# First layer's transposed scores: one head to a 32-row tile, two row groups at a time, one exponential over two banks

## The chip, the cores and the metric

The kernel runs on all eight cores of one Trainium2 chip. Each core gets all 32 batches of the activations (rotated so that its own four come first), computes the first layer on all of them, because that layer's quantisation needs a maximum over the whole tensor, and the later stages on its own four. There is no exchange between cores. The metric is the device time of the slowest core in microseconds (us). A core has five engines, each with its own queue in program order: PE (matrix products, with its weight loads shown as PEld), DVE (vector), ACT (scalar and exponential), POOL, and SP, which here issues transfers only. They meet through semaphores.

## The reference, cut to what matters

```python
x   = x + xattn0(layernorm(x), ctx, ctx)        # 16 heads of 8 columns, biases
x   = x + ffn0(layernorm(x))                    # fake-quantised by one scale over the whole tensor
x   = x + xattn1(layernorm(x), ctx, ctx)        # with a mask, no q/k bias
out = x + moe(layernorm(x))                     # 16 experts, top 4, one shared

def xattn0(q, k, v):
    qh, kh, vh = heads(q @ Wq.T + bq), heads(k @ Wk.T + bk), heads(v @ Wv.T + bv)
    p = softmax(qh @ kh.T / sqrt(8))            # 32 batches x 16 heads x 128 x 128
    return merge(p @ vh) @ Wo.T + bo
```

x and ctx are 32 x 128 x 128 in float32.

## The kernel before, in words

**The first layer is a software pipeline** over 32 batches, one step `s` each, with the order of every engine written out by hand (line 230 on). In a step, batch `s` gets its plain scores, batch `t = s-3` its transposed scores and exponentials, batch `o = s-4` its product with V, and batch `o-1` its output projection.

- **Plain scores** `scores(b, half)` (L582) put eight heads into two banks of PSUM, two matrices of 32 rows at a time in two row groups of the array, and DVE takes the row maxima of those 1,024 columns (`maxima`, L975). Both halves use banks 0 and 1, so a half is written only when the maxima of the half before are taken.
- **Maxima** are turned (`turn_maxima`, L613, PE), scaled and kept by ACT (`keep_maxima`, L824, tile MT), and stored by a transfer on ACT's own queue as a row of the operand of the transposed scores (`store_maxima`, L831), so that the exponential gets scores less their maximum.
- **Transposed scores** `scores_T(b, g)` (L601) are computed four heads to a product: 97 rows, which are 3 x 32 rows of high and low halves of K (tile KPB) and one row for the maxima, against QDW, in which the four heads' rows of Q stand block by block in 512 columns with zeros elsewhere. There are four such products for a batch, alternating between banks 2 and 3, and after each one exponential over 512 columns (`probs`, L818, tile PT).
- **The product with V** `product_v` (L628) uses four column groups. ACT keeps it (`keep_out_T`, L837, tile OT), PE turns it (`turn_out`, L640), DVE inverts the denominators (L953) and scales (L960), PE turns it again (`turn_normed`, L650), ACT keeps it (`keep_out_F`, L842), PE projects it (`project_out`, L654), and DVE adds it to x (L983).
- **Pieces.** For every chunk of four batches, K, V, the turned normed x (XT) and Q are made once, each in one step, by the list `PIECES`: products L549, L554, L545, L558 into bank 5, kept by ACT, and for K and Q a low half by DVE (`make_low`, L936). A piece waits until bank 5 is kept and its low half made. DVE also spreads K over four heads for the plain scores (`spread_k`, L946).
- **Transfers.** SP stores K's and Q's halves to scratch in HBM and loads them back as the operands of the transposed scores, two slots taken in turn.

The second layer (four batches) uses the same functions in another order, with a mask added by a product before each transposed score. The feed-forward and the expert stage come after each layer.

## Time and profile before

| | |
|---|---|
| device time, median of 3 runs (lowest, highest) | 289.74 us (288.99, 294.91) |
| profiled execution, slowest core (core 1), as the page gives it | span 288.9 us |
| spans of the eight cores in it | 285.5 to 288.9 us |
| granted TensorE clock in the page's slices | nine tenths or more of full speed in all 40 |
| busy share: PE, DVE, ACT, POOL | 93%, 77%, 64%, 55% |
| first layer's first plain scores; first product of V in the step after the last plain scores | 14.82 us; 152.70 us |

The page has no other time for the profiled execution than its span, which lies 0.84 us under the median. A row of a timeline has the start in us, the length in us, engine, line and operation, out<-in with partitions, shapes and count, and in brackets how long the engine was idle before it and who released it. Merged rows carry a count, and PE's lengths include the pipeline's drain, so costs on PE are best read from start to start.

### The profile page before, as it was taken

What the parts mean: (1) busy time and instruction counts of PE and PEld (TensorE: products, weight loads), DVE (VectorE), ACT (ScalarE), POOL (GpSimd) and SP (SyncE); (2) the same over time, 40 slices, a digit from 0 to 9 for tenths busy, and PEclk for the clock granted to TensorE, in tenths of its full rate; (3) what the DMA queues carried; (4) which work ended last, traced back from release to release, by engine and by line L of the source; (5) the groups of instructions that cost most, each with busy time, mean ns of one, the idle gap of its engine ahead of it and who ended that gap; (6) DMA issues with size and microseconds to landing.
All of it is one profiled execution on the core that took longest, in us unless ns stands there. A gap on an engine that the chain in (4) does not pass through costs nothing. (4 is left out here: it accounts for less than half of the span.)

```text
span 288.9 us, 6991 instructions; the slowest of 8 cores (285.5 to 288.9 us)
## 1 busy us (share of the span) xinstructions
PE 269.6 (93%) x2476; PEld 161.7 (56%) x2476; DVE 223.2 (77%) x467; ACT 185.9 (64%) x397; POOL 160.2 (55%) x220
## 2 busy tenths in 40 slices
PE   8998989999999999999999988889899898999995
PEld 8765545655555564564645784238773357644442
DVE  3685978988999989898898865999759316778673
ACT  6326677877878777877878547994231673546653
POOL 9169726069688896999192514983055002107761
PEclk9999999999999999999999999999999999999999
DMA  6656585546556455574420000000003000000000
GB/s 166 193 109 149 153 214 123 176 117 179 169 147 190 132 153 160 144 215 123 119 57 5 2 2 0 1 0 3 0 2 110 1 2 2 0 1 1 2 0 36
DMA packets 26004, 24.27 MB, mean 84 GB/s; under 512 B 4145, under 2 KB 23794, under 8 KB 25970
## 3 DMA queue, kind: packets, MB, share of 16 engines
q1 hardware_dynamic: 21072, 18.91, 23.9%
q0 software_dynamic: 1008, 3.34, 4.2%
q10 hardware_dynamic: 3890, 1.57, 2.3%
q8 instruction: 20, 0.33, 0.5%
q14 instruction: 14, 0.11, 0.1%
HBM read 16.33 MB, written 7.34 MB: 82 GB/s over the span
## 5 line engine op out<-in xcount | busy, mean ns | idle before, releaser
L975 DVE TENSOR_REDUCE M<-PS 128x8 bf16<-128x1024 f32 x72 | 87.5, 1221 | 15.5 <-PE PS L582 14.6
L818 ACT ACTIVATE PT<-PS 128x512 f32<-128x512 f32 x144 | 82.7, 594 | 16.1 <-PE PS L601 13.8
L601 PE MATMUL PS<-QDW,KPB 97*128 97x512 f16 x144 | 47.6, 381 | 2.6 <-DMA QDW<-MT 2.1
L1168 PE MATMUL PS<-onesf 128*128 128x128 f32 x332 | 46.9, 291 | 1.4 <-DVE onesf L1156 1.1
L1168 PEld LDWEIGHTS PS<-onesf 128*128 128x128 f32 x332 | 43.2, 204 | 4.0 <-issue 2.8
L628 PE MATMUL PS<-PT,VR 128*25 128x128 f32 x1152 | 39.0, 275 | 0.1
L628 PEld LDWEIGHTS PS<-PT,VR 128*25 128x25 f32 x1152 | 28.7, 103 | 9.3 <-issue 8.6
L582 PE MATMUL PS<-KD,HL 32*128 32x512 f16 x144 | 27.9, 384 | 3.4 <-DVE M L975 1.8
L1624 POOL TENSOR_TENSOR HLE<-HE,HH 128x512 f16<-128x512 f32 x15 | 17.3, 1158 | 19.2 <-ACT HH L1740 19.1
L164 POOL TENSOR_TENSOR RSTD<-VAR,CONST 128x3 f32<-128x3 f32 (+2 forms) x5 | 3.9, 776 | 37.9 <-DVE VAR L159 37.0
L439 POOL TENSOR_SCALAR NWT<-STATS 128x4 f32<-128x4 f32 x14 | 2.8, 196 | 39.4 <-DVE STATS L135 39.4
L582 PEld LDWEIGHTS PS<-KD,HL 32*128 32x128 f16 x144 | 6.7, 90 | 31.5 <-DVE M L975 18.2
L837 ACT COPY OT<-PS 128x256 f32<-128x256 f32 x36 | 13.4, 373 | 14.5 <-PE PS L628 14.5
L601 PEld LDWEIGHTS PS<-QDW,KPB 97*128 97x128 f16 x144 | 15.8, 110 | 7.1 <-issue 3.1
L953 DVE RECIPROCAL REC<-PS 128x16 f32<-128x16 f32 x36 | 9.0, 249 | 12.9 <-PE PS L640 12.8
L794 ACT ACTIVATE HL<-PS,packed 128x512 f16<-128x512 f32 x17 | 11.7, 689 | 10.6 <-PE PS L549 8.6
L135 DVE BATCH_NORM_STATS2 STATS<-X 128x6 f32<-128x256 f32 x34 | 14.2, 422 | 3.8 <-DMA X<-in_x 3.8
L1537 ACT ACTIVATE SL<-PS,SWX 128x512 f32<-128x512 f32 (+1 forms) x24 | 16.7, 755 | 0.5 <-PE PS L1488 0.5
L640 PE MATMUL PS<-packed,OT 128*128 128x128 f32 x72 | 15.4, 295 | 0.2 <-ACT OT L837 0.2
L654 PEld LDWEIGHTS PS<-packed,OF 128*128 128x128 f32 x72 | 11.9, 191 | 6.4 <-issue 5.7
L1798 DVE TENSOR_TENSOR HU<-PS,SLE 128x512 f32<-128x512 f32 x17 | 11.5, 688 | 4.8 <-PE PS L1630 4.7
L440 POOL TENSOR_TENSOR NWT<-NWT,CONST 128x4 f32<-128x4 f32 x14 | 14.3, 1022 | 1.2
(223 smaller groups left out, 569.4 us busy)
## 6 DMA issues: line engine op xcount, KB each, us to landing
k_scratch<-HL SPq DMA_DIRECT2D x27, 128.0 KB, 3.0
q_scratch<-HL SPq DMA_DIRECT2D x27, 128.0 KB, 2.7
KPB<-k_scratch SPq DMA_DIRECT2D x9, 384.0 KB
QDW<-q_scratch SPq DMA_DIRECT2D x36, 96.0 KB
CX<-in_ctxT SPq DMA_DIRECT2D x9, 256.0 KB, 4.4
X<-in_x SPq DMA_DIRECT2D x6, 256.0 KB, 4.4
w_raw<-in_w POOLq DMA_DIRECT2D x6, 256.0 KB, 4.4
w_raw<-in_w POOLq DMA_DIRECT2D x3, 320.0 KB, 3.9
```

The costliest lines, as they stand in the source:

```text
L135: return nc.vector.bn_stats(STATS[:, which, b:b + 2, :].rearrange("p j s -> p (j s)"), X[:, b:b + 2, :].rearrange("p j d -> p d j"))
L440: link(nc.gpsimd.tensor_tensor(r, v, CONST[:, 1, :], ALU.pow))
L582: ins = nc.tensor.matmul(bank[at + k], HL[rows, u, q_hi, tok], KD[rows, u, :, tok], start=first, stop=True, tile_position=(rows.start, 0))
L601: nc.tensor.matmul(bank[2 + g % 2], KP[u][0:MROW + 1, g, tok], QD[u][0:MROW + 1, g, :, tok], start=first, stop=True).then_inc(st_mm, 1)
L628: ins = nc.tensor.matmul(bank[4][32 * c:32 * c + VS, half * S:(half + 1) * S], values[:, start:start + VS], PT[:, b % 2, n // HG, n % HG * ...
L640: ins = nc.tensor.transpose(bank[6][:, half * S:(half + 1) * S], OT[:, b % 2, half * S:(half + 1) * S], identf)
L818: nc.scalar.activation(PT[:, b % 2, g, :], bank[2 + g % 2], ACT.Exp, scale=SCALE).then_inc(exped, 1)
L837: nc.scalar.copy(OT[:, b % 2, :], bank[4][:, 0:2 * S]).then_inc(ot_kept, 1)
L975: nc.vector.tensor_reduce(M[:, b % 2, 2 * HG * half:2 * HG * (half + 1)], PS[:, at:at + 1024].rearrange("p (h t) -> p h t", t=S), AX.X, AL ...
L1168: nc.tensor.matmul(at, onesf[:, :], onesf[:, :], start=True, stop=True)
L1537: nc.scalar.activation(SL[0:rows, m % RING, :], bank[m % 2][0:rows, :], ACT.Silu, scale=SWX[0:rows, i:i + 1]).then_inc(silu, 1)
L1624: return engine.tensor_tensor(HL[:, j % SLOTS, :], hidden(j), HH[:, j % SLOTS, :], ALU.subtract)
```

## The change

The transposed scores of both layers take one head to a product: 24 rows of K and one row of the maxima in a 32-row group of the array against 128 columns of Q, so eight products for half a batch (a *pair* of row groups), alternating between two row groups and writing two banks, followed by one exponential over both banks. In the first layer both pairs use banks 2 and 3; in the second they take banks 2 and 3, and 0 and 1. The operand with zeros is gone, and with it its clearing by ACT and POOL; the row that multiplies the maxima is set by ACT, which fills three slots of KP. Slots for K and Q become three instead of two, K is loaded by four transfers instead of one. The lists of pieces, of statistics, and of loads move; the order of PE, ACT and DVE in a step is written anew.

```diff
-MROW = 3 * R
+MROW = 3 * DK
+RING_P = 3
-        QDW = sb("QDW", [P, 2, NG * HG * CT // 2])
-        KPB = sb("KPB", [P, 2, NG, CT], F16)
+        QP = sb("QP", [P, RING_P, HG, CT], F16)
+        KP = sb("KP", [P, RING_P, HG, CT], F16)
...
-            return [(KP[u][0:MROW, :, :], scratch.rearrange("(g r) t -> r g t", g=NG))]
+            rows = scratch.rearrange("(g h r) t -> g r h t", g=NG, h=HG)
+            return [(KP[R * g:R * g + MROW, u, :, :], rows[g]) for g in range(NG)]
...
-                PIECES = [(p - 9, 0, p) for p in range(4)]
-                PIECES += [(0, 1, V_PIECE)]
-                PIECES += [(step, 1, p) for step, p in enumerate((K_PIECE, XT_PIECE, Q_PIECE))]
-                PIECES += [(4 * c + p - 5, c, p) for c in range(2, chunks) for p in range(4)]
-                PIECES += [(4 * chunks + p - 5, chunks, p) for p in (K_PIECE, V_PIECE)]
+                PIECES = [(-9, 0, K_PIECE), (-8, 0, V_PIECE), (-7, 0, XT_PIECE), (-7, 1, K_PIECE), (-6, 0, Q_PIECE)]
+                PIECES += [(0, 1, V_PIECE), (1, 1, XT_PIECE), (1, 2, K_PIECE), (2, 2, V_PIECE), (2, 1, Q_PIECE)]
+                PIECES += [(3, 2, XT_PIECE), (4, 2, Q_PIECE)]
+                PIECES += [(4 * c + n - 7, c, p) for c in range(3, chunks)
+                           for n, p in enumerate((K_PIECE, XT_PIECE, V_PIECE, Q_PIECE))]
+                PIECES += [(4 * chunks - 7, chunks, K_PIECE), (4 * chunks - 5, chunks, V_PIECE)]
...
-                                if first and c >= 2 and s == (-3 if c == 2 else 4 * c - 7):
+                                if first and c >= 2 and s == (-4 if c == 2 else 4 * c - 9):
                                     load_ctx(c)
-                                if first and s == (0 if c == 1 else 4 * c - 4):
+                                if first and s == (4 * c - 4 if c < 2 else 4 * c - 6):
                                     store_k(c)
...
-                            if g == 0 and b == 0:
-                                pe.wait_ge(maxed, 2 * TL if first else 2 * (nb - 1))
-                            wait(pe, exped, b * NG + g - 1)
+                            if b == 0:
+                                pe.wait_ge(maxed, 2 * TL if first else 2 * (nb - 1) + pair)
+                            wait(pe, exped, 2 * b + pair if first else 2 * (b - 1) + pair + 1)
...
-                            nc.tensor.matmul(bank[2 + g % 2], KP[u][0:MROW + 1, g, tok], QD[u][0:MROW + 1, g, :, tok],
-                                             start=first, stop=True).then_inc(st_mm, 1)
+                            for h in range(HG):
+                                for k in range(2):
+                                    rows = slice(R * (2 * pair + k), R * (2 * pair + k) + MROW + 1)
+                                    ins = nc.tensor.matmul(bank[at + k][:, h * S:(h + 1) * S], KP[rows, u, h, tok],
+                                                           QP[rows, u, h, tok], start=first, stop=first or h == HG - 1,
+                                                           tile_position=(rows.start, 0))
+                            ins.then_inc(st_mm, 1)
...
-                        def probs(b, g):
-                            act.wait_ge(st_mm, b * NG + g + 1)
-                            wait(act, pv, 2 * (b - 2) + g // 2 + 1)
-                            nc.scalar.activation(PT[:, b % 2, g, :], bank[2 + g % 2], ACT.Exp, scale=SCALE).then_inc(exped, 1)
+                        def probs(b, pair):
+                            act.wait_ge(st_mm, 2 * b + pair + 1)
+                            wait(act, pv, 2 * (b - 2) + pair + 1)
+                            at = 512 * turned_bank(pair)
+                            nc.scalar.activation(PT[:, b % 2, 2 * pair:2 * pair + 2, :].rearrange("p g t -> p (g t)"),
+                                                 PS[:, at:at + 1024], ACT.Exp, scale=SCALE).then_inc(exped, 1)
...
-                            nc.scalar.activation(QDW[:, 0, :], onesf[:, 0:1].to_broadcast([P, NG * HG * CT // 2]),
-                                                 ACT.Copy, scale=0.0).then_inc(zeroed[0], 1)
+                            for u in range(RING_P):
+                                nc.scalar.activation(KP[:, u, :, :].rearrange("p h t -> p (h t)"),
+                                                     onesf[:, 0:1].to_broadcast([P, HG * CT]),
+                                                     ACT.Copy, scale=MSCALE).then_inc(rows_set, 1)
```

How the order of a step comes out is shown at three places. The first is PE, in the middle of the first layer, one step in which the XT piece is made. Before (L582 plain scores, L601 transposed scores, L628 product with V, L545 the piece):

```order
L582 MATMUL PS<-KD,HL 128x512 x2
L628 MATMUL PS<-PT,VR 25x128 x16
L613 MATMUL PS<-packedb,M 16x128
L650 MATMUL PS<-packed,OQ 128x128
L601 MATMUL PS<-QDW,KPB 128x512 x2
L582 MATMUL PS<-KD,HL 128x512 x2
L640 MATMUL PS<-packed,OT 128x128 x2
L654 MATMUL PS<-packed,OF 128x128
L601 MATMUL PS<-QDW,KPB 128x512
L545 MATMUL PS<-packed,XN 128x128 x4
L601 MATMUL PS<-QDW,KPB 128x512
```

and now, on the same engine for the same step (L577 are the plain scores, L601 the transposed ones, L630 the product with V, L642 the turn of OT, L540 the piece, L656 the projection):

```order
L577 MATMUL PS<-KD,HL 128x512 x2
L601 MATMUL PS<-QP,KP 128x128 x8
L630 MATMUL PS<-PT,VR 25x128 x16
L615 MATMUL PS<-packedb,M 16x128
L652 MATMUL PS<-packed,OQ 128x128
L577 MATMUL PS<-KD,HL 128x512 x2
L601 MATMUL PS<-QP,KP 128x128 x8
L642 MATMUL PS<-packed,OT 128x128 x2
L540 MATMUL PS<-packed,XN 128x128 x4
L656 MATMUL PS<-packed,OF 128x128
```

Each half of the transposed scores now stands right behind a half of the plain scores, and the projection behind the piece.

The second place is ACT in the same step. Before (L837 keeps OT, L824 the maxima, L842 OF, L831 is the transfer of the maxima, L818 are the exponentials, L783 keeps the piece):

```order
L837 COPY OT<-PS 128x256
L824 ACTIVATE MT<-PS 16x128
L842 COPY OF<-PS 128x128
L818 ACTIVATE PT<-PS 128x512
L831 DMA QDW<-MT 1x16x128
L818 ACTIVATE PT<-PS 128x512 x3
L783 COPY XNT<-PS 128x512
```

and now (L828 keeps OT, L823 is the transfer):

```order
L811 ACTIVATE PT<-PS 128x1024
L818 ACTIVATE MT<-PS 16x128
L833 COPY OF<-PS 128x128
L823 DMA QP<-MT 4x4x128
L828 COPY OT<-PS 128x256
L811 ACTIVATE PT<-PS 128x1024
L775 COPY XNT<-PS 128x512
```

The copy of OT went from the head of the step to behind the first exponential, the maxima, the copy of OF and the transfer.

The third place is DVE, in the step in which K is spread (once in four steps). Before:

```order
L975 TENSOR_REDUCE M<-PS 128x8
L135 BN_STATS STATS<-X 128x6
L946 TENSOR_SCALAR KD<-HL,packed 128x512 x4
L975 TENSOR_REDUCE M<-PS 128x8
L953 RECIPROCAL REC<-PS 128x16
```

and now (L955 are the maxima, L926 the spread, L916 the low half of Q):

```order
L955 TENSOR_REDUCE M<-PS 128x8
L134 BN_STATS STATS<-X 128x6
L926 TENSOR_SCALAR KD<-HL,packed 128x512 x4
L916 SCALAR_TENSOR_TENSOR HL<-PS,packed,HL 128x512
L955 TENSOR_REDUCE M<-PS 128x8
L933 RECIPROCAL REC<-PS 128x16
L940 TENSOR_TENSOR OQ<-PS,REC 128x128
L963 TENSOR_TENSOR X<-PS,X 128x128
```

The low half of Q came into the step of the spread, between the two maxima, where before it stood in a step of its own; the residual L963 now stands last, behind the scaling L940. The K piece is made in this same step now.

## Rows read from the trace of the kernel before

**Rows 1.** Timeline of PE, a Q step: start, us, line, tiles, shapes, count

```profile
93.89 1.07 PE L628 MATMUL PS<-PT,VR 128*25 128x128 f32 x32
94.78 0.22 PE L613 MATMUL PS<-packedb,M 128*16 128x128 bf16 x1
...
95.09 0.60 PE L601 MATMUL PS<-QDW,KPB 97*128 97x512 f16 x2
95.62 0.39 PE L582 MATMUL PS<-KD,HL 32*128 32x512 f16 x2
95.94 0.44 PE L640 MATMUL PS<-packed,OT 128*128 128x128 f32 x2
96.22 1.02 PE L558 MATMUL PS<-XNT,packed 128*128 128x512 f32 x2
97.08 0.38 PE L654 MATMUL PS<-packed,OF 128*128 128x128 f32 x2
97.30 0.60 PE L601 MATMUL PS<-QDW,KPB 97*128 97x512 f16 x2
```

**Rows 2.** Timeline of PE, the XT piece of the step before

```profile
92.37 0.60 PE L545 MATMUL PS<-packed,XN 128*128 128x128 f32 x4
92.80 0.38 PE L601 MATMUL PS<-QDW,KPB 97*128 97x512 f16 x1
```

**Rows 3.** Timeline of DVE, maxima, spread and a low half

```profile
89.77 1.22 DVE L975 TENSOR_REDUCE M<-PS 128x8 bf16<-128x1024 f32 x1 [0.53 <-PE PS L582]
...
92.29 1.22 DVE L975 TENSOR_REDUCE M<-PS 128x8 bf16<-128x1024 f32 x1
...
94.26 1.22 DVE L975 TENSOR_REDUCE M<-PS 128x8 bf16<-128x1024 f32 x1
...
96.06 1.23 DVE L975 TENSOR_REDUCE M<-PS 128x8 bf16<-128x1024 f32 x1
...
99.81 0.74 DVE L936 SCALAR_TENSOR_TENSOR HL<-PS,packed,HL 128x512 f16<-128x512 f32 x1
100.46 1.22 DVE L975 TENSOR_REDUCE M<-PS 128x8 bf16<-128x1024 f32 x1
```

**Rows 4.** Timeline of ACT with its queue, one early step

```profile
25.44 0.25 ACT L824 ACTIVATE MT<-PS 16x128 f16<-16x128 f32 x1
25.72 0.52 ACTq L831 DMA_DIRECT2D QDW<-MT  x1
26.29 0.69 ACT L794 ACTIVATE HL<-PS,packed 128x512 f16<-128x512 f32 x1 [0.60 <-ACT MT L824]
```

**Rows 5.** Timeline, second layer: from PE to ACT and back

```profile
218.74 0.22 PE L613 MATMUL PS<-packedb,M 128*16 128x128 bf16 x1
...
219.00 0.27 ACT L824 ACTIVATE MT<-PS 16x128 f16<-16x128 f32 x1 [1.72 <-PE PS L613]
...
239.99 0.37 ACT L837 COPY OT<-PS 128x256 f32<-128x256 f32 x1 [1.11 <-PE PS L628]
...
240.42 0.33 PE L640 MATMUL PS<-packed,OT 128*128 128x128 f32 x1 [0.23 <-ACT OT L837]
```

**Rows 6.** The page's groups (busy us, mean ns); then tile QDW's fill (ns)

```profile
L818 ACT ACTIVATE PT<-PS 128x512 f32<-128x512 f32 x144 | 82.7, 594 | 16.1 <-PE PS L601 13.8
...
L582 PEld LDWEIGHTS PS<-KD,HL 32*128 32x128 f16 x144 | 6.7, 90 | 31.5 <-DVE M L975 18.2
...
L850 ACT ACTIVATE QDW<-onesf x1: 3599/3599/3599, 3.6 to 3.6; 128x4096 f32<-128x4096 f32 x1
```

**Rows 7.** Timeline of PE: two waits, and the starts of steps 8 and 24

```profile
27.62 0.38 PE L601 MATMUL PS<-QDW,KPB 97*128 97x512 f16 x1 [0.80 <-DMA QDW<-MT]
...
41.00 0.38 PE L601 MATMUL PS<-QDW,KPB 97*128 97x512 f16 x1 [1.33 <-DMA QDW<-MT]
...
50.06 0.39 PE L582 MATMUL PS<-KD,HL 32*128 32x512 f16 x2
...
119.92 0.39 PE L582 MATMUL PS<-KD,HL 32*128 32x512 f16 x2
```

More of the change, by code:

```diff
@@ L201, in k_loads @@
         def k_loads(scratch, u):
-            return [(KP[u][0:MROW, :, :], scratch.rearrange("(g r) t -> r g t", g=NG))]
+            rows = scratch.rearrange("(g h r) t -> g r h t", g=NG, h=HG)
+            return [(KP[R * g:R * g + MROW, u, :, :], rows[g]) for g in range(NG)]
         def q_loads(scratch, u):
-            rows = scratch.rearrange("(g h r) t -> h r g t", g=NG, h=HG)
-            step = MROW // HG
-            return [(QD[u][step * h:step * (h + 1), :, h, :], rows[h]) for h in range(HG)]
+            rows = scratch.rearrange("(g h r) t -> g r h t", g=NG, h=HG)
+            return [(QP[R * g:R * g + MROW, u, :, :], rows[g]) for g in range(NG)]
         K_PIECE, V_PIECE, XT_PIECE, Q_PIECE = range(4)
         WEIGHTS_FROM = B - 1
-        LEAD = 9
+        LEAD = 12
         WARM_PIECE = 5
@@ L272, in piece_bank @@
                     return bank[6]
+                if first and (c, p) == (1, K_PIECE):
+                    return bank[7]
                 return bank[(0, 1, 6, 5)[p]] if first and c == 0 else bank[5]
@@ L276, in q_slot, with p_slot, turned_bank @@
                 return c % 2
+            def p_slot(c):
+                return c % RING_P if first else P_SLOT1
+            def turned_bank(pair):
+                return 2 if first or pair == 0 else 0
             def v_slot(c):
@@ L319, in layer @@
                 root = sem(f"own_root_{t}") if first else None
-                NPROB = (1 if first else 0) + HG
+                NPROB = (NG if first else 0) + NG
                 def wait(eng, semaphore, value):
@@ L536, in piece @@
                             out = piece_bank(c, p)
-                            if not first or n > 4:
-                                wait(pe, kept, n - 1 if first and n == 5 else n)
+                            if not first or n > 5:
+                                wait(pe, kept, n - 1 if first and n == 6 else n)
                                 wait(pe, low, sum(order[cp] < n for cp in LOWS))
@@ L566, in scores @@
                             if at < 4:
-                                wait(pe, maxed, 2 * b + half - (1 if b < TL else 0))
+                                wait(pe, maxed, 2 * b + half - (1 if b < TL or (b, half) == (TL, 0) else 0))
                             else:
@@ L621, in product_v @@
                             for half in range(2):
-                                pe.wait_ge(exped, b * NG + 2 * half + 2)
+                                pe.wait_ge(exped, 2 * b + half + 1)
                                 for j in range(2):
@@ L660, in turn_biases @@
                             pe.wait_ge(rest_in, 16 * len(rest_loads))
+                            pe.wait_ge(low, low_order[1, K_PIECE] + 1)
                             for l in range(2):
@@ L716, in _ @@
                             for c, p in at_step.get(s, []):
-                                if c < 2 or p in (K_PIECE, Q_PIECE):
-                                    piece(c, p)
-                            if s in (-8, -7):
+                                piece(c, p)
+                            if s == -8:
                                 warm(WARM_PIECE)
@@ L732, in _ @@
                                 ffn_weights_tensor(pe)
-                            if alive(t_):
-                                scores_T(t_, 3)
-                            for c, p in at_step.get(s, []):
-                                if c >= 2 and p in (V_PIECE, XT_PIECE):
-                                    piece(c, p)
                             if s == TL - 1:
                                 warm(WARM_FIRST, bank[4][:, 3 * P:4 * P])
-                            if alive(t_ + 1):
-                                scores_T(t_ + 1, 0)
                         for s in range(START, START if first else LAST):
@@ L869, in _ @@
                                 load_x(act, 2 + X_BY_ACT.index(s))
-                            for c, p in at_step.get(s - 1, []):
-                                if c >= 2 and p in (V_PIECE, XT_PIECE):
-                                    keep_piece(c, p)
-                            if alive(o):
-                                keep_out_T(o)
+                            if alive(t_):
+                                probs(t_, 0)
                             if alive(s - 1):
@@ L892, in _ @@
                                 nc.scalar.activation(SIG[:, :], clips[:, :], ACT.Exp, scale=-1.0).then_inc(expd, 1)
[L893 to L900 removed]
+                            if alive(t_):
+                                probs(t_, 1)
+                            for c, p in at_step.get(s, []):
+                                keep_piece(c, p)
+                            if s == -5:
+                                spread_second_k()
                         for s in range(START, START if first else LAST):
@@ L1122, in build @@
         x_in = [sem(f"x_loaded{n}") for n in range(NC)]
[L1123 to L1124 removed]
+        rows_set = sem("maxima_scale_set")
         ones_set, padded, made = sem("ones_set"), sem("short_tiles_padded"), sem("bias_operands_made")
```

139 lines of the change are left out of this document (51 added, 88 removed).

## The prediction

> **What bounds the kernel now.** I read the page first (the table of shares), then the timeline of one engine at a time through a steady step of the first layer, and last the places where an engine waits for a transfer. PE is busy for 93% of the span, but a merged PE row includes its drain, so the reader should look at the starts: from 93.89 to 97.83 (97.30 and the 0.53 of the pair before) each PE row begins where the one before lets it, and none has an idle time in brackets [rows 1]. DVE in the same steps has one: 0.53 us before the maxima at 89.77, for which PE was late [rows 3]. So PE's own work sets the step, and DVE stands close behind it. Sixteen steps, 8 to 24, take 119.92 - 50.06 = 69.86 us [rows 7], 17.46 us for every four, in which one each of the K, V, XT and Q pieces is made.
>
> **What PE's work costs.** Two transposed products take 0.53 us from start to start, two plain scores, which run side by side in two row groups, 0.32 [rows 1]. The difference, 0.21, is a stream of 512 columns; the rest of the 0.32, 0.11, is the price of going from one division of the array to another. A batch has four transposed products: 0.84 us a step.
>
> **The new transposed scores.** Eight products of 128 columns for a half, in two row groups; I call the time of a half X. Nothing in the trace has this shape. From below: if both groups stream side by side and every weight load is hidden, X is eight quarter-streams in two lanes, 0.21. The nearest row is the product with V: 16 products, with 32 records of loads and streams, in 0.89 [rows 1], 28 ns a record, so there loads of other column groups are hidden. From above: a load row of 32 rows has 90 ns [rows 6]; unhidden ahead of each of four rounds it adds 0.36 to 0.21, X = 0.57; and with one product at a time, 8 x (0.09 + 0.05) = 1.1. I take 0.30, near the product with V, with something for loads. PE's work in a step then falls by 0.84 - 0.60 = 0.24 us.
>
> TensorE: Matmul & The Clock Gate of the Trainium skill (Part 3: Packing small matmuls, The mechanism) says that a weight load overlaps running products only where their row groups differ; by that rule successive loads of one group stay open, and the sum would be that of the third rival below. Its Part 2 (Back-to-back issue gap) has about 81 ns for a load with a product of 128 columns; four rounds of that are 0.32, by which the sum would be 0.3 us higher than mine.
>
> **Where the step's end moves: the copy of OT.** This is the term that decides. In the new order ACT does the first exponential, the maxima, the copy of OF, then issues the maxima's transfer, and only then copies OT; PE's turn of OT waits for that copy, and the piece and the projection stand behind the turn on PE. A transfer issued by ACT holds up ACT's next instruction: at 25.44 the maxima are kept, the issue takes 0.52, and the next ACT work, whose input had long been there, begins 0.60 after the maxima's end [rows 4]. Before, an exponential was already running in that time; now the copy of OT is what is queued behind. From the start of plain scores(s, 0), the chain is: stream 0.21, X, change of division 0.11, product with V 0.89 [rows 1], turned maxima to ACT 0.26 [rows 5], kept 0.25, transfer 0.60 [rows 4], copy of OT 0.37, to PE 0.06 (240.36 to 240.42) [rows 5], turn 0.28, piece Q 0.86, projection 0.22, change 0.11 [rows 1]: 4.22 + X = 4.52 us. PE alone would need only 3.7 to 4.0, so PE waits. The exponential of 1,024 columns does not lengthen this: 512 columns take 0.594, 4,096 take 3.599 [rows 6], 0.84 ns a column, so 1,024 take 1.02; its input is ready about 0.2 after X, so it ends at 0.21 + X + 0.2 + 1.02 = 1.43 + X, while the turned maxima are ready at 1.47 + X. ACT saves 4 x 0.594 - 2 x 1.02 = 0.34 us a step, which is idle time there. That both halves now use the same two banks costs nothing either while the second half is issued at about 1.9 + X.
>
> The four kinds of step:
> - Q and V: 4.52 each (I price V as Q).
> - XT: its piece is 0.43 [rows 2] in place of 0.86, so 4.09.
> - K: the low half of Q now follows spread and statistics between the two maxima. Maxima, statistics and spread take 2.52 (89.77 to 92.29), a low half adds 0.65, the second maxima 1.22, to PE 0.14 (95.48 to 95.62), new scores to maxima 0.44 (95.62 to 96.06) [rows 1, 3]: 4.97, more than the chain's 4.52. Before, this low half fell in another step and DVE's idle time took it.
>
> Sum 4.52 + 4.97 + 4.09 + 4.52 = 18.10 against 17.46: +0.64 for four steps, **+2.5 us** for the sixteen. Steps without a piece have 4.52 - 0.86 = 3.66, and two passes of the maxima at 1.80 each (94.26 to 96.06) need 3.60 whatever PE does [rows 3]; I give them no term.
>
> **Start.** K and V of chunk 2, 0.86 each, move from steps 3 and 4 into steps 1 and 2, where PE waited 0.80 us for a row of maxima [rows 7] and repeated warm-up products. ACT now fills three slots, about 1.9 us each by the column price above, 5.6 in place of 3.6 us; it had no other work until the first K piece was ready, and I cost that at nothing. If that cover were gone, it would be 2.0. POOL loses its clearing. I take **-1.5 us**; bounds 0 and -3.9 (both pieces, and the waits of 0.80 and 1.33 [rows 7] gone). The maxima's transfer is still issued three steps ahead of its use.
>
> **Moved transfers.** SP's context load now stands behind the four K loads, which wait for K's stores; it is also issued earlier by as many steps as its piece moved. Lower bound 0, upper bound +1 us a K step, in all 6; I take 0, as it has two steps to land.
>
> **Second layer.** Four batches, each with 0.34 us less on ACT (1.4 in all), but now four changes of division a batch between mask products and 32-row products: 16 x 0.11 = 1.8 on PE, less 4 x 0.24 = 1.0 of streaming. Between -1.4 and +0.8; I take 0.
>
> **Sum.** -1.5 + 2.5 = +1.0 on the profiled span of 288.9, which lies 0.84 under the median of 289.74: **290.7 us**, no change that can be told. What a measurement of this kernel tells from no change is about 2%, 5.8 us: faster is under 283.9, slower over 295.5.
>
> **Rivals.**
> 1. *DVE becomes the bound, PE's relief counts.* The transfer's issue does not hold the copy of OT (only [rows 4] speaks for it, an early step). Then the chain is 3.62 + X = 3.92 for Q and V, XT is held by the maxima at 3.60, K stays 4.97: 16.41, -1.05 for four steps, -4.2 in sixteen; some of the same in steps 4 to 7 and 24 to 27, -1. With the start: 289.7 - 4.2 - 1 - 1.5 = 283.0. For it: DVE's wait of 0.53 [rows 3] shows what there is to gain. Against: ACT's queue runs in order. Chance 0.17.
> 2. *The same gain, smaller:* the copy is held, but X is at 0.21 and the start gains its 3.9. Then -0.09 on three of four steps, 289.7 + 1.5 - 3.9 = 287.3. It is inside the forecast.
> 3. *Weight loads of one row group are not hidden (slower).* Place: L601 in every step; it decides from X of about 0.5. With X = 0.57 the Q, V and XT steps grow by 0.27 each, 0.81 for four, 3.2 in sixteen, about 1.6 more in the other twelve: 295.5; with X = 1.1 three times that, 305. Speaks for it: four rounds alternate over two groups only, while V's products alternate over four. Chance 0.20 (half of it over 295.5).
> 4. *The change does not do what it says*: an exponential over two banks costs two of one, 1.19. The chain then follows it, +0.13 on some 25 steps: 294. Chance 0.05.
> 5. *The context load comes late* and K steps stretch by up to 1 us each: 296.7. Chance 0.08.
>
> The forecast with its own small doubts has 0.50. Range 283 to 298: it leaves out the far ends of rivals 1 and 3. Faster: most of rival 1 and a little of 2, 0.17. Slower: half of rival 3, most of 5, and a copy of OT that is held longer than I think, 0.25. Same: 0.58.
>
> **What would show each step.** In the new timeline: from plain scores at the head of a step to the product with V is 0.32 + X. ACT's copy of OT begins 0.60 after the kept maxima's end, and PE's turn of OT is released by it, with an idle time of about half a microsecond. K steps last about 5.0 with no idle DVE, Q and V about 4.5, XT about 4.1. The exponential is one row of 1.02. The start of step 8 comes 1 to 2 us earlier than 50.06. I am wrong if PE shows no wait for OT, if X is far from 0.3, or if K's product waits for the context.

## The result, and the profile after

The changed kernel takes **323.78 us** (321.90 to 327.19), against 289.74 before: 1.118 times as long, 95% interval 1.111 to 1.126. The prediction was 290.7 us within 283 to 298: wrong. Medians here are of all runs of a kernel; the ratios, all to the kernel before, leave out runs in which one die was disturbed.

The profiled execution (core 2) spans 321.1 us, 32.2 more than before. The page's clock row, one digit for each fortieth of the span, granted TensorE clock in tenths:

```profile
PEclk9975995699959959959999999999999999999999
```

has seven places at 5 to 7 where before had none. So the trace was read in stretches, from the starts of PE's plain scores:

| stretch | before | after | difference |
|---|---|---|---|
| up to step 8 | 50.06 | 61.38 | +11.3 |
| steps 8 to 24 | 69.86 | 89.11 (to 150.49) | +19.3 |
| behind step 24 | 169.0 | 170.6 | +1.6 |

**An undisturbed stretch is what was forecast.** Timeline of PE, a V step's end, then the head of a Q step (start, length, line, tiles, count, [idle, releaser]):

```profile
101.80 0.44 PE L642 MATMUL PS<-packed,OT 128*128 128x128 f32 x2 [0.62 <-ACT OT L828]
102.07 1.06 PE L549 MATMUL PS<-packed,CX 128*128 128x128 f32 x8
102.96 0.39 PE L656 MATMUL PS<-packed,OF 128*128 128x128 f32 x2
103.28 0.39 PE L577 MATMUL PS<-KD,HL 32*128 32x512 f16 x2
103.51 0.39 PE L601 MATMUL PS<-QP,KP 25*128 25x128 f16 x8
103.83 1.08 PE L630 MATMUL PS<-PT,VR 128*25 128x128 f32 x32
```

The eight products take 0.32 from start to start (forecast 0.30), and there is no price for changing from the plain scores to them (0.23 for two, forecast 0.32). PE waits 0.62 for the copy of OT. ACT in that Q step shows why, and the exponential of 1.02:

```profile
103.94 1.02 ACT L811 ACTIVATE PT<-PS 128x1024 f32<-128x1024 f32 x1 [0.15 <-PE PS L601]
105.00 0.27 ACT L818 ACTIVATE MT<-PS 16x128 f16<-16x128 f32 x1
105.23 0.27 ACT L833 COPY OF<-PS 128x128 f32<-128x128 f32 x1
105.30 0.56 ACTq L823 DMA_DIRECT2D QP<-MT  x1
105.95 0.37 ACT L828 COPY OT<-PS 128x256 f32<-128x256 f32 x1 [0.45 <-issue]
```

Steps 9 to 12 begin at 65.91, 71.03, 75.14, 79.70, step 13 at 84.24: K 5.12, XT 4.11, V 4.56, Q 4.54, together 18.33 (forecast 18.10, before 17.46). That is 3.5 us in steps 8 to 24.

**Three K steps are not.** Steps 13, 17 and 21 with the XT step behind them take 14.3 to 14.7 in place of 9.2: 15.8 us in all. PE, step 17:

```profile
110.91 0.44 PE L642 MATMUL PS<-packed,OT 128*128 128x128 f32 x2 [0.62 <-ACT OT L828]
114.41 2.05 PE L544 MATMUL PS<-CX,packed 128*128 128x512 f32 x2 [3.06 <-issue]
116.25 0.64 PE L656 MATMUL PS<-packed,OF 128*128 128x128 f32 x2
116.82 0.61 PE L577 MATMUL PS<-KD,HL 32*128 32x512 f16 x2
```

K's product is 3.06 late (3.75 and 3.43 in the other two; 0.34 in step 9), and then runs at half the clock: 1.84 to the next start in place of 0.93. DVE in the same step: the spread merged, the low half behind it, and one row from inside the spread:

```profile
109.81 3.84 DVE L926 TENSOR_SCALAR KD<-HL,packed 128x512 f16<-128x512 f16 x4
113.57 0.74 DVE L916 SCALAR_TENSOR_TENSOR HL<-PS,packed,HL 128x512 f16<-128x512 f32 x1
...
110.06 1.12 DVE L926 TENSOR_SCALAR KD<-HL,packed 128x512 f16<-128x512 f16 x1
```

The spreads of this step by their line (shortest, median, longest in ns, first and last start):

```profile
L926 DVE TENSOR_SCALAR KD<-HL,packed x4: 335/733/2281, 109.8 to 113.3; 128x512 f16<-128x512 f16 x4
```

And POOL beside it:

```profile
109.93 1.11 POOL L480 CAST experts_hi<-w_raw 128x1024 f16<-128x1024 f32 x1
111.12 2.12 POOL L482 TENSOR_TENSOR experts_lo<-w_raw,experts_hi 128x1024 f16<-128x1024 f32 x1
```

The four spreads take 3.84 together, where 1.13 is usual (step 9, in rows of 0.35 that overlap). No wait is shown: the rows themselves are long. The one at 110.06 ends at 111.18, just behind POOL's CAST (111.04); the next, 2.28 long, gives way to the last at 113.3, just behind POOL's TENSOR_TENSOR (113.24). In step 13 it is the same, DVE's third row against POOL's second:

```profile
87.96 2.52 DVE L926 TENSOR_SCALAR KD<-HL,packed 128x512 f16<-128x512 f16 x1
...
87.97 2.36 POOL L482 TENSOR_TENSOR experts_lo<-w_raw,experts_hi 128x1152 f16<-128x1152 f32 x1
```

The longest row is 2.52 on each of the eight cores. The low half of Q stands behind the spread on DVE, and K's product waits for it, since a piece begins only when the low half of the piece before is made. SBUF — State Buffer of the Trainium skill (SBUF: two separate sides) says that DVE's fast two-port instructions and POOL share a port pair, locked for a whole instruction, so that the other blocks fully. These rows agree: the spread, f16 from and to SBUF, is held to the end of POOL's instruction, 2.52 us beside 2.36.

What changed between the two kernels is when POOL gets there. Its chain of work (normalise two chunks, add the bias, split the weights) is released by DVE's statistics. The chain's first row in one cycle of four steps, before:

```profile
77.01 0.19 POOL L439 TENSOR_SCALAR NWT<-STATS 128x4 f32<-128x4 f32 x1 [1.52 <-DVE STATS L135]
```

and now:

```profile
98.90 0.19 POOL L443 TENSOR_SCALAR NWT<-STATS 128x4 f32<-128x4 f32 x1 [7.09 <-DVE STATS L134]
```

Before, it started 14.2 us ahead of the spread (at 91.25) and needed 14.2 to the end of its split (91.25). Now it starts 10.9 ahead (spread at 109.81) and needs 14.3 (to 113.24).

**The start.** PE, step 1, and the K step 5:

```profile
18.11 0.22 PE L615 MATMUL PS<-packedb,M 128*16 128x128 bf16 x1 [0.73 <-DVE M L955]
20.73 1.08 PE L540 MATMUL PS<-packed,XN 128*128 128x128 f32 x4 [0.41 <-POOL XN L451]
22.49 2.08 PE L544 MATMUL PS<-CX,packed 128*128 128x512 f32 x2 [0.68 <-ACT XNT L775]
...
46.50 1.10 PE L544 MATMUL PS<-CX,packed 128*128 128x512 f32 x2 [1.38 <-DMA CX<-in_ctxT]
```

Behind each of these groups the clock falls. Windows (from and to, length, PE busy, granted clock, transfer share, GB/s):

```profile
20.70:33.30 12.60, 11.19 (x42) 0.61 0.50 136
47.00:61.00 14.00, 13.72 (x131) 0.52 0.57 155
```

Before, 14 to 50 us had 1.00 throughout. Of the 11.3 us, 5.9 are lost by the head of step 3 (33.81 against 27.93), the rest behind it.

### The profile page after: what moved, and what is told of

The parts are those of the page before. It is cut to its first block and busy times, and to the rows that moved or that the text cites. A ratio compares the mean times of both kernels' runs of the same rounds, so it can differ in the third digit from the quotient of the medians.

```text
span 321.1 us, 7702 instructions; the slowest of 8 cores (313.4 to 321.1 us)
## 1 busy us (share of the span) xinstructions
PE 272.5 (85%) x2892; PEld 175.8 (55%) x2892; DVE 236.5 (74%) x467; ACT 187.8 (58%) x327; POOL 153.5 (48%) x217
## 5 line engine op out<-in xcount | busy, mean ns | idle before, releaser
L955 DVE TENSOR_REDUCE M<-PS 128x8 bf16<-128x1024 f32 x72 | 87.4, 1221 | 22.8 <-PE PS L577 21.2
L811 ACT ACTIVATE PT<-PS 128x1024 f32<-128x1024 f32 x72 | 73.8, 1027 | 15.1 <-PE PS L601 14.4
L630 PE MATMUL PS<-PT,VR 128*25 128x128 f32 x1152 | 42.4, 291 | 0.0
L630 PEld LDWEIGHTS PS<-PT,VR 128*25 128x25 f32 x1152 | 30.9, 110 | 5.3 <-issue 1.0
L642 PE MATMUL PS<-packed,OT 128*128 128x128 f32 x72 | 16.2, 307 | 18.1 <-ACT OT L828 17.9
L577 PE MATMUL PS<-KD,HL 32*128 32x512 f16 x144 | 29.9, 412 | 1.4 <-ACT HL L786 0.8
L601 PE MATMUL PS<-QP,KP 25*128 25x128 f16 x576 | 29.7, 224 | 0.8 <-ACT PT L811 0.8
L601 PEld LDWEIGHTS PS<-QP,KP 25*128 25x128 f16 x576 | 21.9, 97 | 13.6 <-issue 4.9
L544 PE MATMUL PS<-CX,packed 128*128 128x512 f32 x18 | 13.5, 844 | 13.0 <-issue 10.9
L828 ACT COPY OT<-PS 128x256 f32<-128x256 f32 x36 | 13.4, 373 | 14.9 <-issue 12.1
L642 PEld LDWEIGHTS PS<-packed,OT 128*128 128x128 f32 x72 | 7.5, 144 | 24.1 <-ACT OT L828 23.9
L963 DVE TENSOR_TENSOR X<-PS,X 128x128 f32<-128x128 f32 x36 | 10.4, 288 | 12.8 <-PE PS L656 12.8
L926 DVE TENSOR_SCALAR KD<-HL,packed 128x512 f16<-128x512 f16 x32 | 18.2, 630 | 0.0
L656 PEld LDWEIGHTS PS<-packed,OF 128*128 128x128 f32 x72 | 13.1, 211 | 8.3 <-issue 6.9
L818 ACT ACTIVATE MT<-PS 16x128 f16<-16x128 f32 x36 | 9.6, 266 | 13.0 <-PE PS L615 12.1
```

The lines of the kernel that those rows point to most:

```text
L544: ins = nc.tensor.matmul(out[:, :], WK[:, weights, :], CX[:, u, :], start=True, stop=True)
L577: ins = nc.tensor.matmul(bank[at + k], HL[rows, u, q_hi, tok], KD[rows, u, :, tok], start=first, stop=True, tile_position=(rows.start, 0))
L601: ins = nc.tensor.matmul(bank[at + k][:, h * S:(h + 1) * S], KP[rows, u, h, tok], QP[rows, u, h, tok], start=first, stop=first or h == HG - 1,
L630: ins = nc.tensor.matmul(bank[4][32 * c:32 * c + VS, half * S:(half + 1) * S], values[:, start:start + VS], PT[:, b % 2, n // HG, n % HG * ...
L642: ins = nc.tensor.transpose(bank[6][:, half * S:(half + 1) * S], OT[:, b % 2, half * S:(half + 1) * S], identf)
L811: nc.scalar.activation(PT[:, b % 2, 2 * pair:2 * pair + 2, :].rearrange("p g t -> p (g t)"), PS[:, at:at + 1024], ACT.Exp, scale=SCALE).th ...
```

## The experiments

Theory A: POOL's long instructions hold DVE's spread, because the change moved the input statistics (LEAD from 9 to 12, one of the "lists of statistics"): those of a chunk are now complete two steps ahead of the next spread in place of three, so POOL's chain of normalisations, bias and weight splitting reaches the splitting when the spread comes. The held spread makes K's product late, and the clock falls behind the wait. The waits of step 1 and of step 5 do the same in the start. Rival R: the new order of the K step alone. Rival C: the clock falls, or the start is long, for another reason. Rival G: the change also dropped a wait of POOL for DVE's spread (`spread_done` in step 4c - 2, ahead of bias and splitting), and POOL's normalisations stand four steps earlier in its list.

**Statistics one step earlier in the cycle** (`e1`).

```diff
-        LEAD = 12
+        LEAD = 13
-    ... b - 10 if b < 3 * CB else b - LEAD
+    ... b - 10 if b < 3 * CB else b - 12 if b < 4 * CB else b - LEAD
```

> The changed kernel with one list put back in phase: DVE's statistics of the input, from the fifth chunk on, one step earlier in the cycle of four (the change had moved them), so POOL's chain of normalisations, bias and weight splitting starts about 4.5 us earlier against DVE's spread of K. Theory A (POOL's long instructions hold the spread: rows of 2.3 to 2.5 us in place of 0.35, then K's product waits 3.1 to 3.8 us, then the clock is at its lower level): no spread row over 0.6 us in steps 13, 17 and 21, K steps of about 5.1 us, no clock loss there, steps 8 to 24 take about 73 to 74 us in place of 89.1, total about 306 to 309. Rival R (the new order itself, the low half behind the spread and K's product behind that half, makes the late product): the three waits stay at over 3 us, total within 3 us of 323.

308.96 us, 1.065 (1.060 to 1.070), as expected. All the spreads on the profiled core (count, shortest, median, longest in ns, first and last start):

```profile
L926 DVE TENSOR_SCALAR KD<-HL,packed x32: 279/347/402, 11.1 to 172.9; 128x512 f16<-128x512 f16 x32
```

No hold is left (at most 0.42 us on any of the eight cores), K's products of steps 13 and 17 wait 0.39 and 0.34, steps 9 to 13 take 18.33 again, and the sixteen from step 8 take 73.4 in place of 89.1. POOL's chain now starts 14.4 us ahead of the spread of step 13 (72.89 to 87.31). The total is 14.8 us lower (15.4 by the ratios), by one list. Rival R falls, and rival G with it: POOL's dropped wait and its earlier normalisations are still as the change left them.

**The kernel before, with its statistics one step later** (`e2`).

```diff
-        LEAD = 9
+        LEAD = 8
```

> The kernel before with only its input statistics one step later in the cycle of four, so that POOL's bias and weight splitting fall on the spread of K. Theory A: spread rows of 1 to 2.4 us appear in two to four of the steps 13, 17, 21 and 25, each making DVE 2 to 4 us late, of which PE's 0.5 us of slack takes a little: total 5 to 14 us over the kernel before, 294 to 304. Rival R (only the new order is to blame): spread rows as before, total within 2 us of the kernel before.

312.82 us, 1.080 (1.074 to 1.086): 22 us slower than before by moving a DVE instruction of 0.42 us; more than expected. DVE, POOL and PE of its step 13:

```profile
72.18 4.78 DVE L946 TENSOR_SCALAR KD<-HL,packed 128x512 f16<-128x512 f16 x4
...
72.89 1.21 POOL L476 CAST experts_hi<-w_raw 128x1152 f16<-128x1152 f32 x1
74.18 2.36 POOL L478 TENSOR_TENSOR experts_lo<-w_raw,experts_hi 128x1152 f16<-128x1152 f32 x1
...
78.15 0.61 PE L582 MATMUL PS<-KD,HL 32*128 32x512 f16 x2 [4.04 <-DVE M L975]
```

The hold appears in steps 13, 17, 21 and 25 (4.78, 3.90, 4.18, 3.84), and the clock is at 0.65 behind the first (78 to 90). The expectation left the clock out. So the hold belongs to the phase between POOL and DVE, not to the new form of the scores. POOL's wait for the spread, which this kernel still has, doesn't prevent it, as it only keeps the chain behind the spread of the cycle before.

**Warm-up products in the wait** (`e3`).

```diff
+    if s in (13, 17, 21):
+        warm(10, bank[4][:, 3 * P:4 * P])
     for c, p in at_step.get(s, []):
         piece(c, p)
```

> The changed kernel with ten warm-up products (about 2.9 us) on PE ahead of K's product in steps 13, 17 and 21, where it waits 3.1 to 3.8 us. It separates the wait itself from the clock behind it. If the wait lowers the clock (theory A's second part): the granted clock stays at its upper level behind the three waits, K's product takes 0.86 in place of 1.84 us, the step after 4.1 in place of 5.3, about 1.7 to 2.2 us less for each, total 5 to 6 us under the changed kernel; the waits for the low half remain. If the clock has another cause (rival C): no change, or up to 1 us slower where a core has no wait in one of the steps.

321.80 us (319.15 to 325.51), 2.0 less in the median, inside the spread of the runs; 5 to 6 were expected. In the three places the second part of the theory holds: the windows of the profiled core (4) around them,

```profile
84.00:95.00 11.00, 8.31 (x112) 1.00 0.42 111
107.00:116.00 9.00, 7.60 (x106) 1.00 0.38 107
127.00:137.00 10.00, 7.65 (x92) 1.00 0.33 95
```

against 0.64 to 0.66 behind the three waits of the changed kernel (89 to 98, 111 to 121, 135 to 145), and the step behind takes 4.11 (89.99 to 94.10). But this core then waited 1.89 for the context in step 25, and the clock fell there instead; the other cores span 310.8 to 317.5. The total follows the slowest core.

**Warm-up products in the start** (`e4`).

```diff
-    if 0 <= s < TL and s != 1:
+    if 0 <= s < TL:
         warm(WARM_FILL, bank[4][:, 3 * P:4 * P])
...
     for c, p in at_step.get(s, []):
+        if s == 1:
+            warm(2, bank[4][:, 3 * P:4 * P])
         piece(c, p)
```

> The changed kernel with seven more warm-up products (2.0 us) in step 1: three behind its first plain scores, two ahead of each of its two pieces, where PE waits 0.73, 0.41 and 0.68 us. If these waits cost the clock from 20 to 33 us (theory A, start): the clock stays at its upper level there, step 3 starts at 28 to 29.5 in place of 33.8, and the context load for the K piece of step 5, which came 1.4 us late, may no longer be late, which would save the second stretch at the lower clock (47 to 61 us) too: total 5 to 11 us under the changed kernel. If the start is set by chains of other engines (rival C): total 0 to 2 us over the changed kernel.

322.16 us, 1.111 (1.106 to 1.116), not the 5 to 11 less that were expected. Windows, and K's product of step 5:

```profile
20.70:33.30 12.60, 11.39 (x86) 1.00 0.59 166
46.00:61.00 15.00, 14.72 (x131) 0.50 0.41 103
```

```profile
45.38 2.05 PE L544 MATMUL PS<-CX,packed 128*128 128x512 f32 x2 [4.08 <-DMA CX<-in_ctxT]
```

The clock stays up and step 3 starts at 30.00 in place of 33.81, near what was expected. The gain is then waited away: the context lands when it lands, and step 8 starts at 61.42, without the edit at 61.38. Rival C falls for the clock, but what the total gains is set by the next late thing.

**The context of chunk 3 earlier** (`e5`).

```diff
-    if first and c >= 2 and s == (-4 if c == 2 else 4 * c - 9):
+    if first and c >= 2 and s == (-4 if c == 2 else 1 if c == 3 else 4 * c - 9):
         load_ctx(c)
```

> The changed kernel with one transfer moved on SP's queue: the context of chunk 3 is loaded in step 1 in place of step 3, where it stands behind the low half of Q and the four loads of K. In the changed kernel it is issued at 38.7 us and lands at 46.5, 1.4 us after PE could begin K's product of step 5; the clock is at its lower level from 47 to 61 us behind that wait. Theory A2 (this wait costs itself and the clock behind it): the product of step 5 starts at about 45, the stretch behind it stays at the upper level, total 6 to 8 us under the changed kernel, 315 to 318; the three late steps 13, 17 and 21 stay. Rival (the transfers are crowded there, so that another one comes late in its place, the projected x or Q's rows): total within 2 us of the changed kernel, with a new wait for a transfer on PE or DVE before 50 us.

323.07 us, 1.107 (1.102 to 1.112), where 315 to 318 were expected. The place behaves as expected: no wait, the clock at 1.00 from 46 to 63, step 8 at 54.84 in place of 61.38. Most of those 6.5 us are lost again on the slowest core. Behind the late product of step 13 its clock stays low for 17 us (85 to 102), and the context of step 25 comes 1.06 late. Seven of eight cores span 309.5 to 314.6.

**The three together** (`e6`): `e1`, `e4`, and every context load from chunk 3 on three steps earlier, not before step 1.

> The changed kernel with three causes taken away together: input statistics one step earlier (no hold of the spread by POOL), seven more warm-up products in step 1 (the clock from 20 to 33 us), and every context load from the fourth chunk on three steps earlier (chunk 3 in step 1). Step 1 with warm-ups alone gained nothing in the total because PE then waited 4.1 us for the context; together they should add up: step 3 at 30 us, K's product of step 5 at about 41.5, step 8 at about 52, then 18.3 us for every four steps, step 24 at about 125, and 170.6 behind it as in the changed kernel: total 294 to 298. If something else is late in the start: 300 to 306.

301.02 us, 1.041 (1.034 to 1.047). By the ratios, alone they gave 15.4, 2.2 and 3.2 us; together 22.6. The interval of the changed kernel is itself 2.2 us to either side, so the totals don't show that the repairs help each other. The starts of step 8 do: 61.42 with `e4`, 54.84 with `e5`, 51.28 with all three, against 61.38. On core 0 step 24 starts at 124.65, 73.4 for the sixteen, and that core spans 295.4, as forecast. Two cores (297.9 and 298.9) have a clock of 0.983; on the slowest it is at 0.50 from 165 to 170, at the end of the layer. That is one part of what the expectation missed. The other is that the device time of a run lies about 1.8 us above the span of its slowest core (300.75 for 298.9 here), in every kernel.

**The copy of OT ahead of the transfer** (`e7`), on top of the three.

```diff
-    if alive(s - 1):
-        store_maxima(s - 1)
     if alive(o):
         keep_out_T(o)
+    if alive(s - 1):
+        store_maxima(s - 1)
```

> The kernel with the three causes away and one exchange on ACT: the copy of OT ahead of the issue of the maxima's transfer. It takes the held copy (PE waits 0.62 us for it in every step but K's) away, but the issue then stands ahead of the second exponential. Theory of the prediction: PE's wait of 0.62 goes; ACT, with two exponentials of 1.02, maxima, two copies, the hold and a piece of 0.6 to 0.7, then needs about 4.1 us a step, so Q and V steps take 4.1 to 4.2 in place of 4.55: total 2 to 4 us under the kernel with the three causes away. If the hold of ACT were no cost (rival 1 of the prediction) the wait would stay or another of the same size take its place: within 1 us.

301.44 us, 1.040 (1.036 to 1.044): no gain in the total, but the step is shorter. PE and ACT of a V step:

```profile
66.37 0.54 ACTq L825 DMA_DIRECT2D QP<-MT  x1
66.44 0.38 ACT L830 COPY OT<-PS 128x256 f32<-128x256 f32 x1
66.88 0.44 PE L642 MATMUL PS<-packed,OT 128*128 128x128 f32 x2
67.02 1.02 ACT L813 ACTIVATE PT<-PS 128x1024 f32<-128x1024 f32 x1 [0.19 <-PE PS L601]
```

The wait of 0.62 is gone: the transfer's issue now lies beside the copy and the exponential waits for PE. Steps 8 to 11 of core 4 take 3.99, 5.12, 3.59 and 4.03, 16.7 in place of 18.3. My 4.1 to 4.2 for ACT as the bound was wrong. But with shorter steps the spread of step 13 comes 12.8 us behind the start of POOL's chain (61.51 to 74.34 on core 0), and the chain needs 14.6 to the end of its split (76.10). So it runs into the spread again:

```profile
77.88 2.04 PE L544 MATMUL PS<-CX,packed 128*128 128x512 f32 x2 [2.54 <-issue]
```

with the four spreads at 2.79 (74.34 to 77.13) beside POOL's TENSOR_TENSOR of 2.37 (73.73 to 76.10). The spans go from 289.6 to 299.3, by how often and with what clock a core is hit.

**The maxima's transfer on SP** (`e8`): its issue taken out of ACT's list and put at the end of SP's step, on top of the three.

> The kernel with the three causes away, and the maxima's transfer issued by SP in place of ACT, at the end of SP's work of the same step: neither the copy of OT nor the second exponential is held. By the prediction's chain: Q and V steps 3.9 to 4.0, XT steps 3.6 to 3.7, K steps still 5.1 (DVE), 16.6 us for every four against 18.3: total 5 to 9 us under the kernel with the three causes away, 286 to 291. Rival: SP's queue, which waits for the low halves and for K's stores to land, makes the row of maxima late, and PE's transposed scores wait for it: steps of 4.5 us or more stay.

308.22 us, 1.059 (1.050 to 1.068). The rival came: on the profiled core PE waits 3.57 for the row of maxima in the start,

```profile
42.59 0.61 PE L606 MATMUL PS<-QP,KP 25*128 25x128 f16 x8 [3.57 <-DMA QP<-MT]
```

since SP issues it behind K's and Q's loads. The steady steps are 4.0, 5.1, 3.6 and 4.0, as in `e7`, and the hold comes back too (2.54 in step 13).

**POOL's splitting in quarters** (`e9`), on the changed kernel, nothing moved.

```diff
-    nc.gpsimd.tensor_copy(hi[:, cols], w_raw[:, cols]).then_inc(w_split, 1)
+    for part in parts:                  # four quarters of cols
+        ins = nc.gpsimd.tensor_copy(hi[:, part], w_raw[:, part])
+    ins.then_inc(w_split, 1)
     ...                                 # the subtraction in the same way
```

> The changed kernel with POOL's two long instructions of the weight splitting (1.1 and 2.1 to 2.4 us) each cut into four, nothing moved. Theory A says that one spread row is held for as long as the POOL instruction that runs when it would begin: no spread row over 0.8 us, the four of a step together 2 to 3 us in place of 3.8, K's product in steps 13, 17 and 21 waits 0.5 to 2 us in place of 3.1 to 3.8, and the clock falls at most once there; total 309 to 316. If it is POOL's running as such that holds DVE, however long its instructions are, the four spreads still take 3.8 and the total stays within 3 us of 323.

325.12 us, but its runs go from 310.0 to 338.5, too far apart for a verdict. The rows say what was asked. The longest spread of the slowest core is 651 ns against 2524 (658 at most on the eight cores),

```profile
L932 DVE TENSOR_SCALAR KD<-HL,packed x32: 283/348/651, 11.6 to 187.2; 128x512 f16<-128x512 f16 x32
```

the four of step 13 together 1.94,

```profile
87.47 1.94 DVE L932 TENSOR_SCALAR KD<-HL,packed 128x512 f16<-128x512 f16 x4
```

and K's product waits 0.7 to 1.2 in steps 13 and 17. The length of POOL's instruction sets how long one row is held.

**The low half ahead of the spread** (`e12`), on the changed kernel: the two loops on DVE exchanged.

> The changed kernel with one exchange on DVE in the steps of the spread: the low half of Q, for which K's product waits, ahead of the spread in place of behind it. It tells what the change's order adds to POOL's hold. Theory A with the order as a part: K's product comes at once in every K step (no wait of 0.34 or of 3.1 to 3.8 us), but the spread is still held, the second maxima behind it are late, and PE waits for them ahead of the next plain scores, 1.5 to 2.5 us in steps 13, 17 and 21; each such step is shorter by about 1 to 2 us, total 2 to 6 us under the changed kernel. If the order is the whole cause (rival R): no wait of over 1 us is left in these steps, total 14 to 16 us under the changed kernel.

321.43 us, 1.108 (1.100 to 1.117): 2 to 3 us less, inside the intervals. K's product comes at once; the wait stands behind it, at the next plain scores (core 1):

```profile
84.35 0.61 PE L577 MATMUL PS<-KD,HL 32*128 32x512 f16 x2 [3.26 <-DVE M L955]
```

So the order chooses where PE waits; the hold is the cause.

**Short POOL instructions** (`e10`): `e7` with the quarters, and the bias in halves.

> The kernel with the three causes away and the copy of OT ahead of the maxima's transfer, in which steps of 4.0 us made the cycle of four (16.7) as short as POOL's work in it, so that the spread was held again (waits of 2.0 and 2.5 us); now with POOL's weight splitting in quarters and its bias in halves. Theory A: no spread row over 0.8 us, K's waits at most 1.5 us, the clock at its upper level from 20 to 160 us on nearly all cores, so that the slowest core takes what the undisturbed cores took, 290 to 293. Otherwise (another wait, as for the row of maxima at 44 us, lowers the clock all the same): 296 to 301.

304.81 us, 1.050 (1.042 to 1.058), where 290 to 293 were expected: not better than `e7`. The fastest core spans 288.6, but its K steps still wait 2.42 and 2.12. Four spreads in a row each meet another of POOL's short instructions. Step 13 of that core, POOL's quarters merged:

```profile
71.39 2.66 DVE L936 TENSOR_SCALAR KD<-HL,packed 128x512 f16<-128x512 f16 x4
...
70.97 2.94 POOL L489 TENSOR_TENSOR experts_lo<-w_raw,experts_hi 128x288 f16<-128x288 f32 x4
```

No row is over 0.82, and the sum is as long as in `e7`. The expectation counted the longest hold, not how many there are.

**DVE's load over two steps** (`e11`): `e10`, the low half ahead of the spread, and two of a chunk's four spreads one step earlier.

```diff
-    spread_k(c)                         # four spreads in step 4c - 3
+    spread_k(c, range(2 * (s - 4 * c + 4), 2 * (s - 4 * c + 4) + 2))   # two in 4c - 4, two in 4c - 3
```

> The kernel of short POOL instructions with DVE's load spread over two steps: the low half of Q ahead of the spread, and two of the four spreads of a chunk one step earlier, where DVE has idle time. K steps 4.5 to 4.7 us in place of 5.1, the step before 4.1 to 4.3 in place of 4.0, K's product without a wait: 0.3 us less for every four steps and fewer spreads in one place to be held: total 1 to 3 us under the kernel of short POOL instructions, 287 to 291. Rival: the step before becomes DVE's bound, no gain.

293.02 us (289.24 to 296.22), 1.004 (0.999 to 1.008). Spans are 285.3 to 290.0, the mean clock 0.987 on the slowest core and 0.999 or more on the others. PE's waits are now for DVE's maxima:

```profile
77.55 0.39 PE L585 MATMUL PS<-KD,HL 32*128 32x512 f16 x2 [1.08 <-DVE M L966]
```

Four steps take 17.6 (59.91 to 77.55 on core 1), no less than the 17.46 of before [rows 7]; a gain of 1 to 3 us over `e10` was expected and 11.8 came, most of it the clock (the total, at 287 to 291 expected, came out above). The whole loss is gone with the new scores and exponential still in, and no gain is left, as PE waits for DVE. But DVE is still held in these steps. Two spreads with POOL idle, and two beside its normalisation and bias (69.29 to 71.79):

```profile
53.13 0.61 DVE L936 TENSOR_SCALAR KD<-HL,packed 128x512 f16<-128x512 f16 x2
...
69.34 1.88 DVE L936 TENSOR_SCALAR KD<-HL,packed 128x512 f16<-128x512 f16 x2
```

The other two of this chunk take 1.21, beside the splitting (at 75.15). Steps 8 to 11 of the same core, in which no spread is held, take 16.2 together (51.49 to 67.69), 1.2 less than four steps of before. So a gain is there, and the rest of the hold takes it back; no run here has this order without a hold behind step 12.

## Why the prediction was wrong

- **The form of the scores: right.** X was 0.32 (0.30), the exponential 1.02, an undisturbed Q step 4.54 (4.52), XT 4.11 (4.09), K 5.12 (4.97), four steps 18.33 (18.10). Rivals 3 and 4 fall: of a load's 0.09 [rows 6] at most 0.03 a round stays open (0.32 less 0.21 of stream, over four rounds). TensorE: Matmul & The Clock Gate of the Trainium skill (Back-to-back issue gap) has about 81 ns for a load with a product of 128 columns; four rounds of two products side by side take 0.32, 0.08 each, and the trace agrees.
- **The copy of OT: right.** The 0.60 of [rows 4] held it in every undisturbed step: PE waited 0.62, and `e7` takes that away by an exchange on ACT.
- **A list without a term: the step that failed.** The sum gave the moved statistics no term and no reason for that, and the K step of 4.97 took the spread at its usual length; POOL's work got one sentence ("loses its clearing"). The statistics start POOL's chain, and its place in the cycle decides whether DVE is held: 15.8 us in the trace, about 15 by `e1`. The profile of before had the parts. POOL's splitting and DVE's spread in it:

```profile
89.12 2.13 POOL L478 TENSOR_TENSOR experts_lo<-w_raw,experts_hi 128x1024 f16<-128x1024 f32 x1
...
91.25 1.12 DVE L946 TENSOR_SCALAR KD<-HL,packed 128x512 f16<-128x512 f16 x4
```

  The one ends at 91.25, where the other begins: there was no room for a later start of POOL's chain. In steps 13 and 21 of before the spread even began 0.3 ahead of the split's end (73.69 and 74.02 in step 13) and took 1.35 and 1.38 in place of 1.12.
- **The context: wrong, in the bound.** Under "Moved transfers" the upper bound was +1 us a K step "in all 6" and I took 0, with two steps to land. In step 5 it was issued only at 38.69, behind the stores of Q and the four loads of K, and took 7.8 us to land (46.5). Rival 5 had the place at 1 us a step. The price was 6.5 us for that one step (`e5`).
- **The start: wrong.** I took -1.5 with bounds of 0 and -3.9; it was +11.3. Steps 1 and 2 did get the pieces, but the waits around them (0.73, 0.41, 0.68) brought the clock down for 12.6 us, and the context of step 5 cost most of the rest. With both repaired step 8 still starts 1.2 later than before (`e6`).
- **The common fault: the clock as a constant.** Before, it was at its upper level everywhere, and every term was priced at it. A late K product cost its wait and then 1.8 to 2.4 us at 1.2 in place of 2.4 GHz; the upper bounds of all waits were too small by that.
- **Behind step 24:** +1.6. Of this 0.9 lie in the last eight steps of the first layer, to which the sum gave nothing, and 0.7 behind them, within the bounds for the second layer.
- No rival was the hold by POOL. Rival 1's gain (16.41 for four steps) is nearly there in `e7` (16.7), and there in `e11` (16.2), when no spread is held.

Left open: what decides whether a given wait lowers the clock. 1.38 us did in step 5 of the changed kernel, 1.33 did not before [rows 7]. In `e7` the same wait of 2.54 in step 13 did on core 0 and did not on core 3 of one execution (K's product is 2.04 long on the one, 1.10 on the other). The stretch behind lasted from about 5 to 17 us.

## What to carry to other kernels

When an edit moves a short instruction, follow what it starts on other engines, and lay the long instructions of POOL beside those of DVE that are of the kind of this spread (f16, from SBUF to SBUF); a row that is longer than its kind and ends with another engine's row may have been held, though no wait is shown. Where PE is at its upper clock, price a wait with the slower stretch behind it, and look at the slowest of the cores, since one hit on one core sets the time. Two of three repairs gained only 2 to 3 us alone, as the next late thing waited behind them; together the three gained 22.6 us.

## What the runs showed of the hardware

- One DVE instruction of 0.35 us took up to 2.52 us beside a POOL instruction of 2.36 us; of four in a row, each end of a POOL instruction let one through (1.23 and 2.52 in step 13 beside 1.21 and 2.36 on POOL). Quartering POOL's instructions cut the longest row to 0.65 us in `e9`, and the four of step 13 together to 1.94.
- Adding seven products of 0.29 us to a start with three short waits kept the granted clock at 1.00 where it had been 0.61, and brought step 3 forward by 3.8 us.
- A context load of 256 KB took 7.8 us to land in the crowded start and 10.4 us at most in `e4`; the median is 5.0.
- Eight products of 25 rows in two row groups took 0.32 us with all their weight loads.
